# Row loads of an attention stage: batch 0 during the first q, k, v pairs, batches 1 and 2 behind all stores, and a semaphore of its own for the root's buffer

### What is the reference?

```python
def layernorm(x): return (x - mean(x)) / sqrt(var(x) + 1e-5)

def attn_a(x):                      # 16 groups of 16 tokens in each sequence of 256
    q, k, v = xh @ Wq.T + bq, xh @ Wk.T + bk, xh @ Wv.T + bv
    return softmax(q @ k.T) @ v

def attn_b(x):                      # the flat (256 x 384) result is read as 16 heads x 256 x 24
    qkv = (x @ W_qkv.T + b_qkv).reshape(b, 16, -1, 3 * 8)
    q, k, v = split(qkv, 3, axis=-1)
    ctx = softmax(q @ k.T / sqrt(8)) @ v
    return ctx.transpose(0, 2, 1, 3).reshape(b, -1, 128) @ W_out.T + b_out

def ffn(x):                         # product-key experts (top 8 of 4 heads) and a gated MLP
    ...

x = x + attn_a(layernorm(x))        # x: 32 x 256 x 128, float32
x = x + ffn(layernorm(x))
x = x + attn_b(layernorm(x))
x = x + ffn(layernorm(x))
```

### Which lines change?

The load of batch 0 is issued after step 1 of the stage qkv, that is behind the store of pair 1 and the landing of the store of pair 0. The loads of batches 1 and 2 move into the stage attn_b: batch 1 in step -2, batch 2 in step -1 behind the padded copies of batch 0. The root on GpSimd (`pair_rstd_pool`) waits for `a_rstd_free`, which ScalarE raises by a drain after it has normalised the pair, instead of `a_h_free`, which ScalarE raises once the transposed pair is there.

```diff
--- before.py
+++ after.py
@@ -217,6 +217,7 @@
         a_h_free = sem("a_h_free")
         a_h = sem("a_h")
         a_rstd = sem("a_rstd")
+        a_rstd_free = sem("a_rstd_free")
         a_ht = sem("a_ht")
         a_ht_copied = sem("a_ht_copied")
         a_qk = sem("a_qk")
@@ -368,8 +369,8 @@
                 return
             pool.wait_ge(a_mv, 1)
             pool.sem_inc(a_mv, -1)
-            pool.wait_ge(a_h_free, 1)
-            pool.sem_inc(a_h_free, -1)
+            pool.wait_ge(a_rstd_free, 1)
+            pool.sem_inc(a_rstd_free, -1)
             pool.tensor_scalar(rstd2[:, p, :, 1], mv2[:, p, :, 1], EPS, None, ALU.add)
             pool.drain()
             pool.tensor_tensor(rstd2[:, p, :, 0], rstd2[:, p, :, 1], exponents[:, 0:1].to_broadcast([P, 2]), ALU.pow)
@@ -389,6 +390,7 @@
                 i = eng.activation(h2[:, p, half, :], x2(k + 2, half), ACT.Identity, scale=rstd2[:, p, half, 0:1],
                                    bias=rstd2[:, p, half, 2:3])
             i.then_inc(a_h, 1)
+            eng.drain().then_inc(a_rstd_free, 1)
 
         def pair_turn_pe(pe, k, p):
             if not is_pair(k, 2):
@@ -701,10 +703,7 @@
                     sp.sem_inc(b_stored[1 - p], -16)
                     sp.sem_inc(b_slot_free, 1)
 
-            def first_loads(sp):
-                for k in range(3):
-                    load(sp, k, k)
-            run_pairs(sp, step, after={NB - 4: first_loads})
+            run_pairs(sp, step, after={1: lambda sp: load(sp, 0, 0)})
 
 
 
@@ -747,7 +746,7 @@
                     sp.wait_ge(b_cleared, 4)
                 if is_pair(k):
                     pad(sp, p, q_xt2, q_pad2, b_qt2_copied, b_padded2)
-                if is_pair(k, 3) and not at(k, -3, -2, -1):
+                if is_pair(k, 3) and not at(k, -3):
                     load(sp, k + 3, (p + 3) % 4)
             run_batches(sp, step)
 
@@ -1445,6 +1444,7 @@
             dve.sem_inc(b_slot_free, 2)
             dve.sem_inc(a_mv_free, 2)
             dve.sem_inc(a_h_free, 2)
+            dve.sem_inc(a_rstd_free, 2)
             dve.sem_inc(b_rows_free, 4)
             dve.sem_inc(b_smax_free, 2)
             dve.sem_inc(b_qx_free, 4)
```

### What did one profiled run look like?

One profiled execution on the slowest core, in us unless ns is written; L12 is line 12 of the kernel. 1 busy time (PEld: TensorE's weight loads), 2 busy tenths in 40 slices (PEclk: granted clock), 3 DMA queues, 4 the chain that ended last, 5 costly groups with the idle time before them and its releaser, 6 DMA issues. The chain is left out here.

```text
span 2723.4 us, 88412 instructions
## 1 busy us (share of the span) xinstructions
PE 2528.3 (93%) x29840; PEld 2117.7 (78%) x29840; DVE 2181.9 (80%) x6379; ACT 1488.9 (55%) x2757; POOL 1729.2 (63%) x2505
## 2 busy tenths in 40 slices
PE   5889999999999998769999999889999999999998
PEld 4779999999999998335555555489989989988997
DVE  5778888888888887657777777478888888888886
ACT  4655555555555554427777777655555555555553
POOL 4667787787787777442222222167787787787785
PEclk9999999999999999979999999999999999999999
DMA  3000000000000000343333333001000000000000
GB/s 127 0 13 19 16 19 19 15 19 19 16 18 19 19 16 21 127 97 56 54 54 54 54 54 54 17 19 24 19 24 24 19 24 24 19 24 24 19 24 23
DMA packets 214627, 89.26 MB, mean 33 GB/s; under 512 B 146464, under 2 KB 196896, under 8 KB 213792
## 3 DMA queue, kind: packets, MB, share of 16 engines
q1 hardware_dynamic: 214560, 88.40, 14.2%
HBM read 21.24 MB, written 16.78 MB: 14 GB/s over the span
## 5 line engine op out<-in xcount | busy, mean ns | idle before, releaser
L274 PE MATMUL ps_g<-diag,onehot 128*128 128x64 f16 x8192 | 523.8, 246 | 25.7 <-PEq L1341 12.0
L274 PEld LDWEIGHTS ps_g<-diag,onehot 128*128 128x128 f16 x8192 | 477.2, 123 | 55.1 <-issue 50.5
L274 PE MATMUL ps_w<-h_parts,w_high 128*128 128x128 f16 x5120 | 486.5, 220 | 34.4 <-PEq L1317 33.4
L1257 ACT ACTIVATE act<-ps_w 128x512 f32<-128x512 f32 x640 | 381.0, 595 | 214.4 <-ACTq L1256 213.7
L274 PEld LDWEIGHTS ps_pv<-up_rows,hid 128*128 128x128 f32 x4096 | 477.1, 192 | 21.8 <-issue 4.1
L274 PE MATMUL ps_pv<-up_rows,hid 128*128 128x128 f32 x4096 | 478.3, 275 | 3.2 <-PEq L1351 3.1
L274 PE MATMUL ps_w<-h_parts,w_low 128*128 128x128 f16 x2560 | 457.9, 220 | 0.0
L794 DVE TENSOR_REDUCE row_max<-ps_sim 128x2 f32<-128x512 f32 x512 | 345.2, 690 | 132.0 <-DVEq L793 126.8
L274 PEld LDWEIGHTS ps_w<-h_parts,w_high 128*128 128x128 f16 x5120 | 394.5, 98 | 66.2 <-issue 53.9
L1291 ACT ACTIVATE w_parts_t<-weight_t 128x512 f16<-128x512 f32 x128 | 80.7, 630 | 639.7 <-ACTq L1290 639.7
L1088 DVE TENSOR_TENSOR hid<-ps_g,act 128x512 f32<-128x512 f32 x512 | 340.8, 684 | 94.2 <-DVEq L1083 94.1
(11 more groups left out here) (142 smaller groups left out, 4806.7 us busy)
## 6 DMA issues: line engine op xcount, KB each, us to landing
diag<-w_parts_t SPq DMA_DIRECT2D x512, 64.0 KB, 2.0
q_pads<-q_xt SPq DMA_DIRECT2D x256, 64.0 KB, 2.1
qkv_scratch<-qkv_sb SPq DMA_DIRECT2D x32, 384.0 KB, 2.4
rows<-qkv_scratch SPq DMA_DIRECT2D x32, 384.0 KB, 4.5
x_all<-in_x SPq DMA_DIRECT2D x4, 1024.0 KB, 12.3
out_x<-x_all SPq DMA_DIRECT2D x64, 64.0 KB, 1.5
w_full<-in_down_t SPq DMA_DIRECT2D x1, 1024.0 KB, 6.2
up_rows<-in_up_rows SPq DMA_DIRECT2D x1, 1024.0 KB, 13.8
```

Of the source, the lines that this page charges most:

```text
L274: return pe.matmul(o, l, r, start=start, stop=stop)
L1257: return eng.activation(act[:, p, c:c + 4, :].rearrange("p c t -> p (c t)"), ps_w[:, b % 2, :], ACT.Silu)
```

### What were the times without the change?

| what | before |
|---|---|
| three runs, us | 2720.58, 2721.46, 2723.47 |
| median, us | 2721.46 |
| profiled execution: its own time, us | 2725.26 |
| profiled execution: span, us | 2723.4 |
| mean granted TensorE clock | 0.987 |
| busy share PE / PEld / DVE / ACT / POOL | 93 / 78 / 80 / 55 / 63 % |

### What was expected?

The prediction took the end of the q, k, v stage as bound by a wait for a store slot. 7.5 us won less 2 us leaves 5.5; less 1.5 gives 4 us, from 2721.5 to 2717.5 us, range 2713 to 2723.

### Did it help?

Change in run time: -0.26%.

| what | before | after |
|---|---|---|
| median, us (12 runs each, same chip) | 2723.82 | 2716.53 |
| lowest to highest, us | 2720.58 to 2726.78 | 2714.49 to 2718.71 |
| ratio, 95% interval | | 0.9974 [0.9966, 0.9983] |
| profiled execution: its own time, us | 2725.26 | 2716.33 |
| profiled execution: span, us | 2723.4 | 2714.6 |

By the ratio the kernel is 0.26% faster, 7.1 us of 2723.82 (4.6 to 9.3 by the interval); the two medians lie 7.29 us apart. The profiled spans differ by 8.8 us, and 7.3 us of that are there when attn_b ends: its last output product starts at 1756.3 instead of 1763.6 (tile `ctx_t`). The remaining 1.5 us arise behind it, in ffn2, which the change does not touch, and are within the 4 to 6 us by which runs of one kernel differ.

What follows compares the result with a forecast made beforehand.

Steps and rivals of the forecast that it cites:

- The wait ahead of pair 30: End of the q, k, v stage: without loads ahead of the stores, VectorE's add of pair 30 starts 7.3 us earlier.
- From there to the first transpose of attn_b: From the add of pair 30 to attn_b's first transpose: the whole chain taken as 7.5 us earlier.
- The give-back at the padded copies: Start of attn_b: batch 0's padded copies queue behind the load of batch 1, delaying the first score products; charged 2 us.
- The front cost of load 0: First pairs of qkv: batch 0's load precedes pair 2's store and shares transfer engines; charged 1.5 us, not recovered later.
- The new semaphore: Root on GpSimd: worth nothing, since VectorE's statistics release it, not the buffer; it starts 0.29 us after they end.
- The feared case: Batch 2's load also interleaves with the padded copies, eating 7.5 us; batch 0's load stalls first pairs 4.5 us: 2726 us.

### Why was the prediction right in its direction and too small?

The prediction was a gain of 4 us, with 2717.5 us in a range of 2713 to 2723. The median is 2716.53 us and the gain 7.1 us (4.6 to 9.3). That the two times lie only 1 us apart is partly luck: the forecast counted from 2721.46, the median of three runs, and the median of all twelve is 2723.82, from which 4 us less would be 2719.8. The outcome held likeliest, a change within 0.2% (0.58), did not come; faster by over 0.2% had 0.35.

**The main cause.** In the kernel before, SyncE issued three row loads of 384 KB in 96-byte pieces at the end of the q, k, v stage. The first took 0.39 us to issue, the next two, with earlier ones still under way, 2.59 and 2.98 us, and the store behind them 2.91 us. VectorE writes the pairs into two slots in turn, and SyncE gives the slot of one pair back only after it has issued the store of the next. So VectorE stood idle for 8.39 us ahead of the add of pair 30, though the store that emptied its slot had been issued before the loads and had landed some 6.9 us before the slot was given back. With the loads elsewhere it waited 1.06 us, and that add came 7.27 us sooner. When the loads stayed at that time but were issued from ScalarE's queue, the wait fell to the same 1.06 us although the bytes still shared the transfer engines: the time lay in the issue, not in the transfer.

The Trainium skill, DMA: Bandwidth & Descriptors, Issuing engines are not separate DMA queues, says that starting DMAs from several engines only saves the sequencer's time to initiate them, "which is usually small relative to the DMA itself". Here it was not small: 2.59 to 2.98 us of issue beside a landing after 5.4 to 8.0 us, and with the loads issued by ScalarE instead of SyncE the kernel was 3.5 us faster (ratio 0.9987 [0.9978, 0.9996]). The measurement decides for this case.

**The wait ahead of pair 30.** The prediction put the add of pair 30 at 7.3 us earlier; 7.27 us were measured. Right, by the reason that the stores stood behind the loads' issue. It called all 8.39 us a wait for the slot; 1.06 us of them are there without the loads too, and its 7.3 us had left them out already.

**From there to the first transpose of attn_b.** The prediction added 0.2 us; it was 1.20 us. The step that failed is "I take the whole chain to the first transpose as 7.5 us earlier": the long wait had also let TensorE's clock fall to 0.50, so that the product of pair 31 took 2.90 us, and without the wait it took 1.53 us at 1.00. Taking out a wait of 7.5 us also took out its slow clock. By an estimate from the rows that is about 0.5 us of the 1.20; for the rest the store of pair 29, which landed after 5.8 us behind the loads and held the add of pair 31 until 1185.41, had to be early too (it landed after 2.4 us in the kernel after).

**The give-back at the padded copies.** The score products begin with copies of q into zero-padded tiles, and the load of batch 1 now goes out ahead of them. Charged with 2 us; measured, 2.01 us more from the first transpose to the first score product (8.92 instead of 6.91 us). The mechanism was right: with that load moved to the first pairs, the same stretch took 6.88 us. How the charge of 2 us follows from the landing times beside it (4.5 and 2.4 us) was not said, so that it fits so closely is luck. The trace has two parts: 0.5 us for the issue of the load, and the first copy, held in issue for 2.27 us where before it took 0.72 us.

**The front cost of load 0.** The load of batch 0, moved to the first pairs, was charged with 1.5 us, "not recovered later"; from the add of pair 0 to that of pair 28 the kernel lost nothing (71.62 us before, 71.52 after). Two kernels with the new semaphore and no load there took 70.81 and 71.31 us. In the first of them TensorE's clock stayed at 1.00 and the products of pairs 1 and 2 took 1.53 us each; in the second they took 1.81 and 2.60 us, nearly as in the changed kernel (1.79 and 2.60), so the nearer figure for the load alone is 0.2 us, with 0.7 us as the upper one. In the sum this was the largest miss. The rows of the kernel after around the load:

```profile
1105.31 0.38 SPq L690 DMA_DIRECT2D rows<-qkv_scratch  x1
...
1107.97 0.48 SPq L698 DMA_DIRECT2D qkv_scratch<-qkv_sb  x1
...
1108.84 1.02 DVE L659 TENSOR_TENSOR qkv_sb<-ps_w,qkv_bias 128x384 f32<-128x384 f32 x2
```

Issued alone, the load took 0.38 us, the store behind it 0.48 us, and that store landed after 3.4 us. The adds of pairs 1 and 2 wait 0.18 to 1.46 us there, with slow products ahead of them, which leaves slack; the add of pair 3 at 1108.84 does not wait. Two more such loads a few pairs later, where the waits of the changed kernel are at most 0.3 us, cost about 0.6 and 0.8 us. The charge was too high for either place.

**The new semaphore.** Forecast as worth nothing. Alone it gave 0.9997 [0.9988, 1.0006], which agrees, within an interval of 2.5 us to either side; a few tenths of a microsecond stay open.

**The sum.** Forecast -7.3 - 0.2 + 2.0 + 1.5 = -4.0 us; in the trace, over the same stretches, -7.27 - 1.20 + 2.01 - 0.10 = -6.56 us. Counted from the start of the span, the first score product stood 6.67 us earlier, the output product of batch 0 7.2 us (1237.4 instead of 1244.6, the last of its four), and the end of attn_b 7.3 us; what made these last 0.6 us was not followed. The feared case, copies that lose all 7.5 us, did not come.

**What the early load is worth.** With all three loads behind the stores the ratio was 1.0000 [0.9991, 1.0010]: the adds stayed early, but GpSimd's split of batch 0, with which attn_b begins, waited 11.62 us for its rows, and the first score product came at 1196.42, 2.3 us after that of before. The gain needs both halves of the change.

### What carries over to other kernels?

Read how long the issue of a transfer holds its engine, not only when it lands: behind a load of 384 KB in 96-byte pieces the next issue on SyncE's queue took 0.5 to 3.0 us instead of 0.4, and everything that this engine does afterwards in its order, a semaphore that frees a buffer included, waits as long. Spread such loads over time, or give them to an idle engine's queue (3.5 us here), and then check what becomes the last thing awaited: with all three loads merely moved behind the stores the gain was gone. When a long wait goes, count also the clock that comes back with it.

### What did the runs show of the hardware?

- On SyncE's queue a load of 384 KB in 96-byte pieces took 0.38 to 0.39 us to issue with no other load under way and 2.37 to 2.98 us behind one or two such loads; a store of 384 KB in pieces of 1,536 bytes took 0.38 us alone, 0.48, 1.03 and 1.57 us when it was issued 2.7, 2.1 and 1.6 us after a lone load, and 2.91 us behind three loads in a row. The load issued 0.63 us behind a store (1173.02 and 1172.39) was not held; that the number of pieces makes the difference was not tested.
- The blocking belongs to the queue: while ScalarE's queue was held for 7.31 us by three loads, stores on SyncE's queue were issued in 0.37 us, and only their landing grew, from 2.4 us to 4.6 and 5.2 us (3.0 us for the one issued just before the loads).
